# Causal attention with a token-ordered output projection, the mask inside VectorE's maximum, and the chunks of a head on other PSUM banks

## The chip, the cores and the metric

The kernel runs on one core of a Trainium2 chip. A core has a matrix engine, TensorE (PE in the profile), that writes to the PSUM memory; three engines for elementwise work, VectorE (DVE), ScalarE (ACT) and GpSimd (POOL); SyncE (SP), which here issues transfers; and DMA queues between the chip's large memory and the core's SBUF. Each engine runs an instruction stream of its own, and the streams meet at semaphores. The metric is the device time of one execution in microseconds (us); lower is better.

## The reference

One layer with a norm behind each of its two parts, in float32:

```python
# attention: T = 1024 tokens, M = 256 channels, H = 16 heads, D = 128
q, k = rope(x @ w_aq[h]), rope(x @ w_ak[h]); v = x @ w_av[h]
s = q @ k.T / D;  s = where(j > i, -1e30, s)        # causal
o = softmax(s) @ v
r = sum over h of o @ w_ao[h]
x = layernorm(x + r)
# mixture: 16 experts, the best 2 of each token, and a shared one
x = layernorm(x + moe(x))
```

The rotary product is `rope(y) = y * cos + swap(y) * sin`, where swap exchanges the two halves of a head's channels.

## The kernel before, in words

**Precision.** TensorE works on a reduced float32 type. Each operand is split into a high part (a copy in that type) and a low part (the rest), and a product is three matmuls: high by high, high by low, low by high (`three`, lines 80 to 82). ScalarE or VectorE makes the high part, VectorE or GpSimd the low one by a subtraction.

**Order.** `attention()` holds the first part and `experts()` the second. In each, every engine's program is written out by hand; no planner sets the order. `attend_walk` calls an engine's `step(f, p, fs, i)`: head 0 is written out, then a loop of three passes with four heads each (1 to 12), then heads 13 to 15, then three more steps for what is left of head 15. Here `f` is the head, `p` its pair, `fs` its place within the pass and `i` one of eight steps.

**A step.** Step `i` makes the scores of 128 queries (tile `i`) against the first (i+1) × 128 keys: `scores` on TensorE, three matmuls for each 512 keys (lines 634 to 637), in one of two score banks pairs `S_ps[i % 2]`. A fourth kind of matmul (line 638) adds the mask to the last 128 keys: an identity matrix in bf16 by a triangle of large negative numbers. VectorE takes the negated row maximum from PSUM (line 526), ScalarE the exponential with that maximum as its bias, from PSUM to `probs` in SBUF, with the row sums (line 447). The scores of step i wait until the exponential of step i−2 has read their bank (line 625).

**Turning.** TensorE transposes `probs` of tile (i−2) % 8 into two PSUM banks `turn`, up to four transposes a bank (line 655; so at steps 0 and 1 stand tiles 6 and 7 of the head before). ScalarE copies each to the high parts `PT_full` or `PT_diag` (line 438), VectorE subtracts for the low parts (line 539). Before a bank is reused TensorE waits for that low part (`turn_bank_free`).

**Values.** At step 6 the values of tiles 0 to 3 are formed, at step 2 those of tiles 4 to 7 of the head before: 12 or 24 matmuls into the bank `O_ps`, channels by tokens. They wait for the low part of the last turned tile:

```python
pe.wait_ge(turn_lo, turn_no(f, 7 if g == 0 else 3))
```

Ahead of them TensorE spreads the reciprocals of the row sums over the partitions: four transposes of a broadcast column (line 694). ScalarE copies those to `spread` (line 433), VectorE multiplies `O_ps` by it into `o_buf` (line 563), and two operations split `o_buf` into `OT` (lines 418 and 514).

**Chunks.** One more product stands in each step, between the scores and the turn, on a bank that is free then (`chunk_at`, `chunk_bank`). At even steps it is a half of the next head's queries or keys (`w_qk` by `xT`, six matmuls of 512 columns). At odd steps of odd heads it is a quarter of the next pair's values (12 matmuls of 256 columns), of even heads a quarter of the previous pair's output projection (six matmuls of 512 columns, channels by tokens), which VectorE adds to `r_acc` (line 495). Queries and keys are read by ScalarE to `flat` (line 407); VectorE multiplies `flat` by the cosines (line 484), SyncE's transfers swap the halves of `flat`, GpSimd multiplies by the sines and adds (lines 353, 357); ScalarE and GpSimd split the sum (lines 413, 338).

**The seam.** Behind the last step four chunks project the last pair. SyncE loads x anew, by tokens. `experts()` transposes `r_acc` back to tokens (`turn_back`, line 1296), VectorE adds x (line 1115), takes the statistics (line 1118) and normalizes (line 1132); meanwhile TensorE transposes the router's weights (line 1312).

Of the kernel before, what the change touches and what calls it, by code (L numbers as in the profile page):

```python
# [36 lines left out]
P = 128  # L37
# [21 lines left out]
TURNS = {0: [(0, 0, 0), (1, 1, 1)], 1: [(2, 2, 0), (3, 3, 1)], 2: [(5, 4, 0)], 3: [(6, 5, 0)],  # L59
         4: [(7, 6, 0)], 5: [(8, 7, 0)], 6: [(10, 8, 0), (11, 9, 1)], 7: [(12, 10, 0), (13, 11, 1)]}  # L60
SPREAD = {2: 4, 6: 9}
TURN_OF = {k: j for turns in TURNS.values() for k, j, _ in turns}
NEVENT, NTURN = 14, 12
LATE = 5
# [20 lines left out]
def event_no(f, k):  # L85

    if isinstance(f, int) and f <= 0:
        return max(0, k + 1 - LATE) if f == 0 else 0
    return NEVENT * f + k + 1 - LATE


def turn_no(f, j):

    if isinstance(f, int) and f <= 0:
        return max(0, j - 3) if f == 0 else 0
    return NTURN * f + j - 3
# [13 lines left out]
def rotation_no(f, i):  # L110

    return 4 * f + 5 + i // 2
# [15 lines left out]
def rotated_at(f, fs, i):  # L128


    at = f if isinstance(f, int) else 1
    if i % 2 or i == 0 and at == 0 or at >= H or at == H - 1 and i > 0:
        return None
    if i == 0:
        return "k1", fs % 2, rotation_no(f - 1, 6)
    return ["q0", "k0", "q1"][i // 2 - 1], (fs + 1) % 2, rotation_no(f, i - 2)


def chunk_at(f, p, fs, i):
# [4 lines left out]
    if at >= H - 1 or at == 0 and i % 2:  # L144
        return None
    kind = (["q0", "o00", "k0", "o10", "q1", "o01", "k1", "o11"] if fs % 2 == 0 else
            ["q0", "v0", "k0", "v1", "q1", "v2", "k1", "v3"])[i]
    number = 9 + i // 2 if at == 0 and isinstance(f, int) else 8 * f + 5 + i
    return kind, number, (4 * f + 1 + i // 2 if i % 2 else rotation_no(f, i)), 4 * p + 5 + i // 2


def attention(nc, ctx, x, wq, wk, wv, wo, cos_t, sin_t, rows_in, x_place, r_acc):
# [6 lines left out]
    xT = [sb("xT_hi", [P, MC, T], F32R), sb("xT_lo", [P, MC, T], F32R)]  # L159
    cos, sin = x_place[:, 0:T], x_place[:, T:2 * T]  # L160
    ident = sb("ident_a", [P, P])
    ident_b = sb("ident_b", [P, P], BF16)
# [3 lines left out]
    raw_o = sb("raw_o", [P, 2, M])  # L166
    w_qk = [[sb(f"w_qk{n}{s}", [P, 2, MC, D], F32R) for s in range(2)] for n in range(2)]
    w_v = [sb(f"w_v{n}", [P, MC, 2, D], F32R) for n in range(2)]
    w_o = [sb(f"w_o{n}", [P, 2, M], F32R) for n in range(2)]
# [1294 lines left out]
```

## Time and profile before

| | |
|---|---|
| median of three runs | 667.5 us (666.62 to 672.1) |
| the profiled execution | 668.19 us |
| its span in the profile | 666.4 us |
| mean granted clock of TensorE over the span | 0.948 |
| attention, first score maximum to last add | 32.6 to 522.2 us |

The profiled execution is one of its own, .7 us above the median; the span is its part between the first and the last instruction. A row of the timeline gives the start, the duration, the engine, the line in the kernel, the operation, the tile written and the tiles read, their shapes, and, in brackets, how long the engine had been idle and what released it. Matmuls are pipelined, so that one's duration reaches into the next ones: what a matmul costs TensorE is the distance from its start to the next start. A row with x4 holds four instructions in a row.

### The profile page before, as it was taken

Reading aid. Unit: us, or ns where it says so; the run is one execution under the profiler, and the core shown is the slowest. Engines: PE = TensorE matmul, PEld = TensorE weight load, DVE = VectorE, ACT = ScalarE, POOL = GpSimd, SP = SyncE. Lnnn points to the kernel's source line nnn. Section 1 sums busy time; section 2 is a strip of 40 time slices with the busy share of each in tenths; the row PEclk is TensorE's granted clock in tenths of the full one; section 3 lists DMA queues with packets and bytes.
Section 4 is the critical chain, followed back from the end, with each engine's and each line's share of the span. In section 5 each row is a group of like instructions: output and inputs, shape, how many; then the busy total and the mean of one; then the engine's idle time right before and its main releaser. Section 6 shows DMA issues by size and latency. Waiting matters only on the chain. (4 is left out here: it accounts for less than half of the span.)

```text
span 666.4 us, 12001 instructions
## 1 busy us (share of the span) xinstructions
PE 579.3 (87%) x3483; PEld 491.6 (74%) x3484; DVE 454.7 (68%) x864; ACT 376.1 (56%) x868; POOL 360.6 (54%) x296
## 2 busy tenths in 40 slices
PE   5699999999999999989999999999987567388940
PEld 4678888888788888868888888888765435278830
DVE  2767867686767768675768687786764777755546
ACT  2456657574655657555747565566654254546744
POOL 3376766666566567655666575565610106525552
PEclk9989999999999999999999999999999878779975
DMA  6332312231214213121322132211130326745533
GB/s 196 88 80 64 80 49 56 57 81 48 52 48 111 49 47 80 49 51 49 82 61 49 48 95 53 60 47 49 41 64 1 97 72 185 227 88 158 157 129 125
DMA packets 62892, 53.68 MB, mean 81 GB/s; under 512 B 13952, under 2 KB 52880, under 8 KB 62832
## 3 DMA queue, kind: packets, MB, share of 16 engines
q1 hardware_dynamic: 60576, 46.74, 27.3%
q0 software_dynamic: 2256, 6.17, 2.6%
q8 instruction: 34, 0.56, 0.4%
q14 instruction: 26, 0.21, 0.1%
HBM read 24.81 MB, written 11.30 MB: 54 GB/s over the span
## 5 line engine op out<-in xcount | busy, mean ns | idle before, releaser
L539 DVE TENSOR_TENSOR PT_diag<-turn,PT_diag 128x128 fp32r<-128x128 f32 (+3 forms) x128 | 61.8, 483 | 68.8 <-ACT PT_diag L438 68.6
L438 ACT ACTIVATE PT_diag<-turn 128x128 fp32r<-128x128 f32 (+3 forms) x128 | 56.0, 437 | 92.7 <-PE turn L655 92.7
L526 DVE TENSOR_REDUCE neg_max<-S 128x1 f32<-128x128 f32 (+7 forms) x128 | 95.3, 744 | 6.4 <-PE S L638 6.3
L338 POOL TENSOR_TENSOR QT<-rotated,QT 128x512 fp32r<-128x512 f32 x32 | 41.5, 1297 | 106.3 <-ACT QT L413 106.2
L447 ACT ACTIVATE probs<-S,neg_max 128x128 f32<-128x128 f32 (+7 forms) x128 | 95.4, 745 | 2.9 <-DVE neg_max L526 2.8
L484 DVE TENSOR_TENSOR rotated<-flat,x_place 128x512 f32<-128x512 f32 x64 | 62.0, 969 | 49.6 <-ACT flat L407 49.4
L353 POOL TENSOR_TENSOR swapped<-swapped,x_place 128x512 f32<-128x512 f32 x60 | 90.9, 1514 | 7.4 <-DMA swapped<-flat 7.4
L655 PE MATMUL turn<-ident_a,probs 128*128 128x128 f32 x576 | 87.5, 275 | 5.8 <-DVE PT_full L539 3.1
L634 PE MATMUL S<-KT,QT 128*128 128x512 f32 (+1 forms) x192 | 75.8, 395 | 9.8 <-ACT probs L447 8.3
L357 POOL TENSOR_TENSOR rotated<-rotated,swapped 128x512 f32<-128x512 f32 x60 | 78.1, 1302 | 8.6
L655 PEld LDWEIGHTS turn<-ident_a,probs 128*128 128x128 f32 x576 | 68.4, 141 | 14.6 <-ACT probs L447 3.0
L338 POOL TENSOR_TENSOR KT<-rotated,KT 128x512 fp32r<-128x512 f32 x32 | 43.9, 1373 | 54.4 <-ACT KT L413 54.4
L635 PE MATMUL S<-KT,QT 128*128 128x512 f32 (+1 forms) x192 | 64.3, 347 | 0.0
L407 ACT ACTIVATE flat<-C 128x512 f32<-128x512 f32 x46 | 27.5, 598 | 57.9 <-PE C L82 57.9
L637 PE MATMUL S<-KT,QT 128*128 128x512 f32 (+1 forms) x192 | 56.3, 348 | 0.0
L958 POOL DMA_INDIRECT rows_out<-out_rows,targets x31 | 29.6, 955 | 35.1 <-ACT out_rows L1049 34.8
L539 DVE TENSOR_TENSOR PT_full<-turn,PT_full 128x512 fp32r<-128x512 f32 x64 | 43.6, 681 | 6.5 <-ACT PT_full L438 6.5
L634 PEld LDWEIGHTS S<-KT,QT 128*128 128x128 f32 x192 | 37.5, 195 | 14.0 <-POOL KT L338 5.4
L438 ACT ACTIVATE PT_full<-turn 128x512 fp32r<-128x512 f32 x64 | 38.3, 598 | 16.2 <-PE turn L655 14.9
L80 PE MATMUL C<-xT_hi,w_qk 128*128 128x512 f32 x92 | 41.2, 447 | 3.1 <-DVE xT_lo L475 3.1
L82 PE MATMUL O<-PT_diag,V 128*128 128x512 f32 (+3 forms) x128 | 41.4, 323 | 0.0
L81 PE MATMUL O<-PT_diag,V 128*128 128x512 f32 (+3 forms) x128 | 41.2, 322 | 0.0
(272 smaller groups left out, 1660.4 us busy)
## 6 DMA issues: line engine op xcount, KB each, us to landing
swapped<-flat SPq DMA_DIRECT2D x128, 128.0 KB, 2.3
x_rows<-rows_in SPq DMA_DIRECT2D x31, 128.0 KB, 2.1
rows_in<-zero_row SPq DMA_DIRECT2D x15, 256.0 KB, 2.9
raw_qk<-L_attn_w_aq SPq DMA_DIRECT2D x16, 128.0 KB, 2.3
raw_qk<-L_attn_w_ak SPq DMA_DIRECT2D x16, 128.0 KB, 2.3
raw_v<-L_attn_w_av SPq DMA_DIRECT2D x16, 128.0 KB, 2.4
raw_o<-L_attn_w_ao SPq DMA_DIRECT2D x8, 256.0 KB, 2.9
raw<-L_ffn_Wu SPq DMA_DIRECT2D x16, 128.0 KB, 2.6
```

The source lines that it names most:

```text
L338: nc.gpsimd.tensor_tensor(lo, raw, hi.bitcast(F32), ALU.subtract).then_inc(ready, 1)
L353: nc.gpsimd.tensor_tensor(swapped[slot][:], swapped[slot][:], sin[:, half * W:(half + 1) * W], ALU.mult).then_inc(sin_done, 1)
L357: nc.gpsimd.tensor_tensor(rotated[slot][:], rotated[slot][:], swapped[slot][:], ALU.add).then_inc(rope_sum, 1)
L438: nc.scalar.activation(out, turn_ps[k % 2][:, 0:n * P].rearrange("p (a b) -> p a b", a=n), ACT.Copy).then_inc(turn_hi, 1)
L447: nc.scalar.activation(probs[:, i % 4, 0:w], S_ps[i % 2][:, 0:w], ACT.Exp, bias=neg_max[:, i:i + 1], accum_out=row_sum[:, i:i + 1]).then_i ...
L484: nc.vector.tensor_tensor(rotated[slot][:], flat[slot][:], cos[:, half * W:(half + 1) * W], ALU.mult).then_inc(cos_done, 1)
L526: nc.vector.tensor_reduce(neg_max[:, i:i + 1], S_ps[i % 2][:, 0:(i + 1) * P], AX.X, ALU.max, negate=True).then_inc(max_ready, 1)
L539: nc.vector.tensor_tensor(turned_place(1, (i - 2) % NT, part)[0], turn_ps[k % 2][:, 0:n * P].rearrange("p (a b) -> p a b", a=n), hi.bitcas ...
L634: pe.matmul(S_ps[i % 2][:, a:b], q[0], KT[0][s][:, a:b], start=True, stop=False)
L635: pe.matmul(S_ps[i % 2][:, a:b], q[0], KT[1][s][:, a:b], start=False, stop=False)
L637: pe.matmul(S_ps[i % 2][:, a:b], q[1], KT[0][s][:, a:b], start=False, stop=b < w)
L655: ins = pe.transpose(turn_ps[k % 2][:, a * P:(a + 1) * P], probs[:, tile % 4, kt * P:(kt + 1) * P], ident[:])
```

## The change

**The mask** becomes an operand of VectorE: `mask` is now 128 × 1024, zeros with the triangle in its last 128 columns. One instruction (line 533 of the new kernel) writes the negated sum of scores and mask to `probs` in SBUF and accumulates its minimum, the negated maximum. The exponential reads and writes `probs` in place, with a scale of −1. The mask matmul is gone, and the scores of step i wait for the maximum of step i−2 and not for its exponential. In the loop heads a MEMSET of one column stands ahead of each such instruction.

**The reciprocals** are no longer spread: their transposes, the copies to `spread` and the product into `o_buf` are gone, and `OT` is split from `O_ps` as it stands. The output projection is turned round, tokens by channels, in four chunks of six matmuls with 256 columns for each head, and VectorE applies the reciprocal as a scalar per partition while it adds a chunk to `r_acc` (two instructions of 256 columns, line 498). `r_acc` is now token by channel, and starts as x itself. So the transposes back, the adds of x, the reload of x and two of the four chunks at the end are gone.

**The chunks** get new places: q0, k0, q1 and k1 at steps 0, 1, 3 and 7; two value chunks at steps 3 and 4 of every head up to 13; the four output chunks at steps 0, 1, 4 and 5. At step 2 no chunk is left, and at step 5 the turn stands ahead of the output chunk. The cosine product reads the chunk from PSUM and no longer `flat` in SBUF, and `rotated` has four buffers. Weights of the output projection are loaded and split by head.

```diff
-TURNS = {0: [(0, 0, 0), (1, 1, 1)], 1: [(2, 2, 0), (3, 3, 1)], 2: [(5, 4, 0)], 3: [(6, 5, 0)],
...
-SPREAD = {2: 4, 6: 9}
...
+TURNS = {0: [(0, 0), (1, 1)], 1: [(2, 0), (3, 1)], 2: [(4, 0)], 3: [(5, 0)],
+         4: [(6, 0)], 5: [(7, 0)], 6: [(8, 0), (9, 1)], 7: [(10, 0), (11, 1)]}
...
+PROJECTED = {0: "q0", 1: "k0", 3: "q1", 7: "k1"}
...
+VALUES = {3: 0, 4: 1}
+PROJECTED_OUT = {0: 0, 1: 1, 4: 2, 5: 3}
...
-    mask = sb("mask", [P, P], BF16)
+    mask = sb("mask", [P, T], BF16)
...
-    rotated = [sb(f"rotated{s}", [P, W]) for s in range(2)]
+    rotated = [sb(f"rotated{s}", [P, W]) for s in range(4)]
...
+    def qk_bank(i):
+        return {0: S_ps[0][:, W:T], 3: S_ps[1][:, W:T]}.get(i, C_ps[:])
+
+    def o_bank(i):
+        return {1: S_ps[1][:, W:T], 5: C_ps[:]}.get(i, O_ps[:])
...
+        def high_out(f, g):
+            act.wait_ge(values_full, 2 * f + g + 1)
+            nc.scalar.activation(OT[0][:, g * W:(g + 1) * W], O_ps[:], ACT.Copy).then_inc(o_hi, 1)
...
-                nc.scalar.activation(probs[:, i % 4, 0:w], S_ps[i % 2][:, 0:w], ACT.Exp,
+                nc.scalar.activation(probs[:, i % 4, 0:w], probs[:, i % 4, 0:w], ACT.Exp, scale=-1.0,
...
-                nc.vector.tensor_tensor(rotated[slot][:], flat[slot][:], cos[:, half * W:(half + 1) * W],
-                                        ALU.mult).then_inc(cos_done, 1)
...
+            dve.wait_ge(flat_ready, number)
+            need(dve, roped, number - 4)
+            nc.vector.scalar_tensor_tensor(dst[:], bank, 1.0 / D if kind[0] == "q" else 1.0,
+                                           cos[:, half * W:(half + 1) * W], ALU.mult, ALU.mult
+                                           ).then_inc(cos_done, 1)
...
+        def add_out(c, bank, number):
+            dve.wait_ge(o_full, number)
+            for a in range(2):
+                t = 2 * c + a
+                ins = nc.vector.scalar_tensor_tensor(r_acc[:, t], bank[:, a * M:(a + 1) * M], recip[:, t:t + 1],
+                                                     r_acc[:, t], ALU.mult, ALU.add)
+            ins.then_inc(o_added, 1)
...
-                nc.vector.tensor_reduce(neg_max[:, i:i + 1], S_ps[i % 2][:, 0:(i + 1) * P], AX.X, ALU.max,
-                                        negate=True).then_inc(max_ready, 1)
+                if not isinstance(f, int):
+                    nc.vector.memset(gate[:, i:i + 1], 0.0)
+                w = (i + 1) * P
+                nc.vector.tensor_tensor_reduce(out=probs[:, i % 4, 0:w], in0=S_ps[i % 2][:, 0:w],
+                                               in1=mask[:, T - w:T], scale=-1.0, scalar=-MASKED,
+                                               op0=ALU.add, op1=ALU.min, accum_out=neg_max[:, i:i + 1]
+                                               ).then_inc(max_ready, 1)
...
-                nc.vector.tensor_tensor(o_buf[:], O_ps[:], spread[:], ALU.mult).then_inc(o_scaled, 1)
...
+        def project_out(c, bank, slot):
+            for a in range(2):
+                t = 2 * c + a
+                ins = three(pe, bank[:, a * M:(a + 1) * M], [OT[b][:, t * P:(t + 1) * P] for b in range(2)],
+                            [w_o[b][slot][:] for b in range(2)], True, True)
+            ins.then_inc(o_full, 1)
...
-            need(pe, probs_ready, NT * f + i - 1)
+            need(pe, max_ready, NT * f + i - 1)
...
-            pe.matmul(S_ps[i % 2][:, w - P:w], ident_b[:], mask[:], start=False, stop=True
-                      ).then_inc(scores_full, 1)
...
-                    ins = pe.transpose(turn_ps[k % 2][:, a * P:(a + 1) * P], col.to_broadcast([P, P]), ident[:])
...
+            if turning and i == 5:
+                pe.wait_ge(probs_ready, NT * f + i - 1)
+                turn(f, fs, tile, TURNS[i][0][0], 0)
...
-        for n in range(4):
-            kind = ["o00", "o10", "o01", "o11"][n]
...
+        pe.wait_ge(o_parted, 2 * H)
+        project_out(2, C_ps[:], (H - 1) % 2)
+        project_out(3, S_ps[0][:, W:T], (H - 1) % 2)
...
-                ordered(nc.vector.tensor_tensor(x1[:, both, 0:M], banks[b][:].rearrange("p (t m) -> p t m", m=M),
-                                                x1[:, both, 0:M], ALU.add))
...
-        turn_back(r_acc, r_turned, False)
```

TensorE from the turn of tile 7 (the end of step 1, of head f−1) to the values of step 2, in a loop head; before:

```order
L655 MATMUL turn<-ident_a,probs 128x128 x4
L75 REGISTER_ALU
L655 MATMUL turn<-ident_a,probs 128x128 x4
L75 REGISTER_ALU
L634 MATMUL S<-KT,QT 128x384
L635 MATMUL S<-KT,QT 128x384
L637 MATMUL S<-KT,QT 128x384
L638 MATMUL S<-mask,ident_b 128x128
L670 ISA
L80 MATMUL C<-xT_hi,w_qk 128x512
...
L694 MATMUL turn<-ident_a,recip 128x128 x4
L75 REGISTER_ALU
L80 MATMUL O<-PT_full,V 128x512
```

and now:

```order
L681 MATMUL turn<-ident_a,probs 128x128 x4
L73 REGISTER_ALU
L681 MATMUL turn<-ident_a,probs 128x128 x4
L73 REGISTER_ALU
L664 MATMUL S<-KT,QT 128x384
L665 MATMUL S<-KT,QT 128x384
L667 MATMUL S<-KT,QT 128x384
L73 REGISTER_ALU
L78 MATMUL O<-PT_full,V 128x512
```

The chunk of queries or keys, the mask and the reciprocals' transposes between the turn and the values are gone; the three score matmuls stay.

VectorE at step 1 of a loop head, from the maximum of tile 1 to the reciprocals behind the low parts of tile 7; before:

```order
L526 TENSOR_REDUCE neg_max<-S 128x1
L488 ISA
L489 TENSOR_TENSOR V<-S,V 128x512
L537 REGISTER_ALU
L539 TENSOR_TENSOR PT_full<-turn,PT_full 128x4x128
L537 REGISTER_ALU
L539 TENSOR_TENSOR PT_diag<-turn,PT_diag 128x4x128
L518 ISA
L519 RECIPROCAL recip<-row_sum 128x4
```

and now:

```order
L531 MEMSET gate 128x1
L533 ISA probs,neg_max<-S,mask 128x256
L533 ISA neg_max 128x1
L481 REGISTER_ALU
L73 REGISTER_ALU
L483 SCALAR_TENSOR_TENSOR rotated<-C,x_place 128x512
L495 REGISTER_ALU
L498 SCALAR_TENSOR_TENSOR r_acc<-S,recip,r_acc 128x256 x2
L554 REGISTER_ALU
L556 TENSOR_TENSOR PT_full<-turn,PT_full 128x4x128
L556 TENSOR_TENSOR PT_diag<-turn,PT_diag 128x4x128
L522 ISA
```

The maximum has become two instructions with a MEMSET ahead, and in place of one operation of 512 columns (a value low here, an add in the other heads) a cosine product and two adds stand between it and the low parts of tile 7.

## Rows read from the trace of the kernel before

**Rows 1.** The page: busy us (share of the span) and instructions of each engine.

```profile
PE 579.3 (87%) x3483; PEld 491.6 (74%) x3484; DVE 454.7 (68%) x864; ACT 376.1 (56%) x868; POOL 360.6 (54%) x296
```

**Rows 2.** Windows, one head: length, busy us per engine, granted clock, DMA share, GB/s.

```profile
236.00:266.00 30.00, 30.00 (x197) 26.28 (x196) 21.97 (x37) 19.35 (x45) 19.87 (x15) 1.00 0.28 70
```

**Rows 3.** Timeline of VectorE: the first maximum of two heads in a row.

```profile
236.46 0.28 DVE L526 TENSOR_REDUCE neg_max<-S 128x1 f32<-128x128 f32 x1
...
266.49 0.28 DVE L526 TENSOR_REDUCE neg_max<-S 128x1 f32<-128x128 f32 x1
```

**Rows 4.** Timeline of TensorE: a mask matmul and the chunk behind it.

```profile
217.93 0.23 PE L638 MATMUL S<-mask,ident_b 128*128 128x128 bf16 x1
...
218.28 0.40 PE L81 MATMUL S<-OT,w_o 128*128 128x512 f32 x1
218.52 0.40 PE L82 MATMUL S<-OT,w_o 128*128 128x512 f32 x1
```

**Rows 5.** Timeline of TensorE: reciprocals' transposes and the second matmul behind them.

```profile
212.03 0.60 PE L694 MATMUL turn<-ident_a,recip 128*128 128x128 f32 x4
...
212.70 0.40 PE L81 MATMUL O<-PT_full,V 128*128 128x512 f32 x1
```

**Rows 6.** Timeline of TensorE: matmuls of 256 columns.

```profile
203.04 0.28 PE L81 MATMUL C<-w_v,xT_hi 128*128 128x256 f32 x1
203.16 0.28 PE L82 MATMUL C<-w_v,xT_lo 128*128 128x256 f32 x1
```

**Rows 7.** Timeline of TensorE: turn of tile 7 and the scores behind it.

```profile
209.12 1.03 PE L655 MATMUL turn<-ident_a,probs 128*128 128x128 f32 x8
209.91 0.42 PE L634 MATMUL S<-KT,QT 128*128 128x384 f32 x1
...
210.52 0.23 PE L638 MATMUL S<-mask,ident_b 128*128 128x128 bf16 x1
```

**Rows 8.** Timeline of VectorE in the same head, steps 1 and 2.

```profile
210.41 0.68 DVE L539 TENSOR_TENSOR PT_full<-turn,PT_full 128x512 fp32r<-128x512 f32 x1
211.00 0.69 DVE L539 TENSOR_TENSOR PT_diag<-turn,PT_diag 128x512 fp32r<-128x512 f32 x1
211.60 0.17 DVE L519 RECIPROCAL recip<-row_sum 128x4 f32<-128x4 f32 x1
...
217.74 0.29 DVE L539 TENSOR_TENSOR PT_diag<-turn,PT_diag 128x128 fp32r<-128x128 f32 x1 [3.79 <-ACT PT_diag L438]
```

**Rows 9.** Timeline of TensorE in head 15, steps 1 and 2.

```profile
484.11 1.06 PE L655 MATMUL turn<-ident_a,probs 128*128 128x128 f32 x8 [0.75 <-ACT probs L447]
...
486.92 0.62 PE L694 MATMUL turn<-ident_a,recip 128*128 128x128 f32 x4 [1.15 <-DVE recip L519]
```

**Rows 10.** Timeline: a chunk's last matmul and the cosine product of that chunk.

```profile
221.91 0.40 PE L82 MATMUL C<-xT_hi,w_qk 128*128 128x512 f32 x1
...
222.99 0.86 DVE L484 TENSOR_TENSOR rotated<-flat,x_place 128x512 f32<-128x512 f32 x1 [0.61 <-ACT flat L407]
```

**Rows 11.** Groups by form: line, engine, operation, count; busy us, mean ns; idle before.

```profile
L526 DVE TENSOR_REDUCE neg_max<-S 128x1 f32<-128x1024 f32 x16 | 19.6, 1225 | 3.2 <-PE S L638 3.2
L539 DVE TENSOR_TENSOR PT_full<-turn,PT_full 128x512 fp32r<-128x512 f32 x64 | 43.6, 681 | 6.5 <-ACT PT_full L438 6.5
L539 DVE TENSOR_TENSOR PT_diag<-turn,PT_diag 128x256 fp32r<-128x256 f32 x32 | 13.1, 409 | 0.0
L519 DVE RECIPROCAL recip<-row_sum 128x4 f32<-128x4 f32 x32 | 5.4, 169 | 0.0
L1271 DVE SCALAR_TENSOR_TENSOR r_acc<-xa,share,r_acc 128x256 f32<-128x256 f32 x8 | 4.4, 549 | 3.3 <-POOL r_acc L962 3.3
```

**Rows 12.** Timeline of VectorE from the last product to the first normalized rows.

```profile
515.97 0.69 DVE L563 TENSOR_TENSOR o_buf<-O,spread 128x512 f32<-128x512 f32 x1 [5.41 <-PE O L82]
...
521.47 0.69 DVE L495 TENSOR_TENSOR r_acc<-S,r_acc 128x512 f32<-128x512 f32 x1 [0.67 <-PE S L82]
524.15 0.69 DVE L1115 TENSOR_TENSOR x_place<-U,x_place 128x512 f32<-128x512 f32 x1 [1.99 <-PE U L1296]
...
529.06 1.38 DVE L1132 TENSOR_SCALAR x_place<-x_place,mean_var,small 128x256 f32<-128x256 f32 x4
```

**Rows 13.** Timeline of TensorE: transposes of the router's weights.

```profile
525.85 0.29 PE L1312 MATMUL Y<-ident_f,rw 16*128 16x16 f32 x2 [0.43 <-DMA bias<-L_ffn_router_bias]
```

More of the change, by code:

```diff
@@ L362, in low_rotated @@
             bufs = QT if kind[0] == "q" else KT
-            low(rotated["qk".index(kind[0])][:], bufs[0][dst][:, cols], bufs[1][dst][:, cols],
+            low(rotated[KINDS.index(kind)][:], bufs[0][dst][:, cols], bufs[1][dst][:, cols],
                 rope_hi, number, roped)
@@ new lines, in project, with values_of @@
+                ins = three(pe, bank, [w_qk[a][slot][:, n, c] for a in range(2)],
+                            [xT[a][:, c, w * W:(w + 1) * W] for a in range(2)], c == 0, c == 1)
+            ins.then_inc(qk_full, 1)
+        def values_of(v, bank):
+            for a in range(2):
+                t = 2 * v + a
+                for c in range(2):
+                    ins = three(pe, bank[:, a * M:(a + 1) * M],
+                                [xT[b][:, c, t * P:(t + 1) * P] for b in range(2)],
+                                [w_v[b][:, c].rearrange("p a b -> p (a b)") for b in range(2)],
+                                c == 0, c == 1)
+            ins.then_inc(v_full, 1)
@@ L686, in step @@
-            g, turning, tile = valued_at(at, i), turned_at(at, i), (i - 2) % NT
-            if g is not None:
-                k, n = SPREAD[i], 2 * f + 1 - g
-                turn_bank_free(f, k)
-                pe.wait_ge(recip_ready, n)
-                for a in range(GT):
-                    col = recip[:, g * GT + a:g * GT + a + 1]
-                    ins = pe.transpose(turn_ps[k % 2][:, a * P:(a + 1) * P], col.to_broadcast([P, P]), ident[:])
-                ins.then_inc(turn_full, 1)
@@ new lines, in step @@
+            if qk:
+                if i == 1:
+                    chunk_read(rotation_no(f, "k0") - 2)
+                if i == 3:
+                    need(pe, o_added, 4 * f - 2)
+                if i == 7 and at > 0:
+                    pe.wait_ge(o_added, 4 * f)
+                if i == 7 and at == 0:
+                    pe.wait_ge(values_lo, 6)
+                pe.wait_ge(qk_split, f + 2)
+                project(qk[0], qk_bank(i), (fs + 1) % 2)
+            if o:
+                if i == 5 and at < H - 2:
+                    pe.wait_ge(values_lo, 2 * f + 6)
+                if i == 5 and at >= H - 2:
+                    chunk_read(4 * (H - 1) - 2 if at == H - 2 else 4 * H)
+                pe.wait_ge(o_split, f)
+                pe.wait_ge(o_parted, 2 * f - 1 + i // 4)
+                project_out(o[0], o_bank(i), (fs - 1) % 2)
@@ L698, in step @@
+            if v and i == 4:
+                pe.wait_ge(values_lo, 2 * f + 5)
+                pe.wait_ge(v_split, p + 2)
+                values_of(v[0], C_ps[:])
+            if turning and i != 5:
                 pe.wait_ge(probs_ready, NT * f + i - 1)
```

405 lines of the change are left out of this document (174 added, 231 removed).

## The prediction

> **What bounds the kernel now.** I read the engine totals first, then the slices, then windows over single heads, then timelines of TensorE and VectorE in one head, and the groups by form for prices. TensorE is busy 87% of the span, and no other engine more than 68% [rows 1]. In a window of one head in the middle it is busy 30.00 of 30.00 us at the full granted clock, while VectorE is busy 21.97, ScalarE 19.35 and GpSimd 19.87 [rows 2]. Two heads start 30.03 us apart [rows 3]. So in the loop TensorE's own instructions set the time: what leaves TensorE is gained, unless a wait takes its place, and VectorE has some 8 us a head to spare, though not at every place. Two stretches are chains of small steps instead: the last values with the output projection behind them, and the start of the second part, up to the normalized rows.
>
> **What leaves TensorE.** Matmuls overlap, so I price by distances between starts. The mask matmul starts at 217.93, the matmul two places on at 218.28; that takes .35 us for one full matmul of .23 or .24 (218.28 to 218.52), so a mask costs .12 [rows 4]. Eight a head are .96. The four transposes of reciprocals take from 212.03, with the first matmul behind them, to 212.70: .67 less .23 is .44 [rows 5], twice a head .88. The output projection goes from 12 matmuls of 512 columns a head (average of two heads) to 24 of 256; one of those starts every .12 us [rows 6], so 24 × .12 less 12 × .23 is +.12. Net per head: −.96 −.88 +.12 = −1.72, a period of 28.31 us if nothing waits.
>
> **The wait that appears.** Before, a query/key chunk and the reciprocals' transposes stand at step 2 between the turn of tile 7 and the values that need its low half, 1.40 plus .35 us of work. The change leaves only the scores there. From the start of the turn to the end of the scores is .79 + .61 (209.12 to 209.91; to the mask at 210.52) = 1.40 us [rows 7]. The low half of tile 7 is ready at 211.00 + .69, 2.57 us after the turn began [rows 8]. Even with VectorE's queue as it is, TensorE would wait 1.17 us where it waited nothing. Head 15 shows the same wait already: 1.15 us ahead of its reciprocals' transposes, after a turn that began at 484.11 [rows 9].
>
> VectorE's queue also gets more in front of those lows: in place of one add of 512 (or a V low), the fused maximum's second instruction, the cosine product of k0 and two adds of 256. In the trace a cosine product begins 1.08 us after the start of its chunk's last matmul (221.91 to 222.99) [rows 10]. In the new order an output chunk of six matmuls, .72, stands between k0's end and the turn, so k0's last matmul starts .95 ahead of the turn and the product starts .13 behind the turn's start. Start to start a 512 operation of VectorE takes .59 to .60 [rows 8], and one of 256 columns .33 (409 ns [rows 11] less the .09 by which neighbours overlap [rows 8]). So: .13 + .60 + 2 × .33 + 2 × .60 + .09 = 2.68, a wait of 1.28. Bounds: 1.17, if ScalarE's halves still come last; with each duration in full and .17 for the accumulator's instruction, as for a small reciprocal [rows 11], .17 + .13 + .68 + .82 + 1.36 = 3.16, a wait of 1.76. A three-operand add of 256 with all operands in SBUF takes 549 ns [rows 11], .26 more for two. I take **1.35**, nearest to start-to-start, since the distances come from this very queue. The period is 28.31 + 1.35 = 29.66, −.37 a head.
>
> Here the rows contradict a rule. One low runs from 210.41 for .68, to 211.09, and the next begins at 211.00 [rows 8]: they overlap by .09. The Trainium skill, "VectorE: DVE Perf Modes", section "The DRAIN you can't avoid", says that the next VectorE operation does not start until the pipeline of the one before is empty. By that rule full durations count, the wait is 1.76 and the time 661.9 rather than 656.3; the rows here side against it.
>
> **The rest of VectorE.** Per head the change adds at most eight adds of 256 (8 × .41), eight accumulator instructions and eight MEMSETs (16 × .17 [rows 11]), 6.0 us, and removes two output products and two adds of 512, 4 × .68 = 2.7. 21.97 + 3.3 = 25.3, under 28.3. The fused maximum I price as the reduction (1225 ns for 1024 columns [rows 11]): lower bound that; upper bound in rival B. Its new output in SBUF lets the score bank go before the exponential, which only relaxes a wait (scores now wait for the maximum alone). At step 2 VectorE sits idle 3.79 us today [rows 8], so the later products have room. The smallest other margin I find, placing the new order by these distances, is .3 us: the values at step 6 behind the low of tile 3. Whatever the cosine product gains or loses with its source in PSUM falls into VectorE's spare time, but for the one of k0 priced above: 0. Four `rotated` buffers, weights loaded by head and moved lows on GpSimd and SyncE stand beside 10 us of GpSimd idle per head [rows 2]: 0; without that cover a late sum would stop scores, one 1.3 us add at most.
>
> **The ends.**
> - Heads 1 to 14: 14 × (−1.72 + 1.35) = −5.2.
> - V chunks move from odd heads to all heads up to 13: head 14 loses two of its average (2 × 12 × .12 = −2.9), head 0 gets two (+2.9), and loses eight masks (.96) and one set of transposes (.44): +1.5.
> - Head 15 gains four projection chunks (4 × 6 × .12 = +2.9), loses 1.84, and two of the chunks fall into waits like the 1.15 [rows 9]: 0.
> - Tail: the last product starts at 515.97 today and the fourth add ends at 521.47 + .69 [rows 12], 6.2 us. After: one copy .60, one low .68, two chunks .72 each, two adds .41 each, handoffs: 3.7. The values start .44 earlier; chunk adds ahead cost .3. Together −2.6.
> - Start of the second part: the sixteen transposes back and four adds of .69 go. The first half's normalization starts at 529.06 today [rows 12]; it can start after the router transposes (525.85 + .29 [rows 13]) and the chain of small operations, some 1.4 us: 527.6, −1.5. The second half loses two adds, less what already overlaps: −1.2. Together −2.7.
>
> **Sum**: −5.2 −2.9 +1.5 +0 −2.6 −2.7 = −11.9. The profiled execution took 668.19 (span 666.4); that gives 656.3. It lies .7 above the median shown, 667.5, so I say 656.
>
> **Rivals.**
> A. *The wait is covered*: the lows come earlier than I place them, or the wait overlaps one that I do not see, and TensorE keeps all it saved. Against it stand the 1.17 that the present queue gives and the 1.15 of head 15. 668.19 − 24.1 − 6.7 = 637.4. Chance .06.
> B. *VectorE becomes the bound* (slower): the fused maximum runs at half the rate of a reduction. From 256 to 512 columns a two-operand operation grows by 681 − 409 ns, 1.06 ns an element [rows 11]; a head has 4608 columns of scores, so half rate adds 4.9 us to VectorE: 25.3 less .09 for some 19 operations that overlap a neighbour is 23.6, and 23.6 + 4.9 = 28.5, and about 3 us of the 3.79 in which it stands at step 2 cannot be filled: 31.3 a head. 668.19 + 14 × 1.27 − 6.7 = 679. It decides from about 1.7 us for 1024 columns, against 1225 ns of the reduction. For it speaks that no row of this trace has a two-operand operation that also accumulates. Against it stands that all two-operand rows with one PSUM operand run at the reduction's rate. Chance .13. The Trainium skill, "DVE: opcode table, instruction layouts, handler registers and perf-mode slots", section "Datapath and trigger behaviour", tells of a built-in scan at half throughput and of a stage that reads its own last result without bubbles; a running minimum could be built either way, and no row here shows which.
> C. *VectorE's queue is later*: durations in full and slower adds, wait 1.75: +.40 × 14 = 5.6, 662, up to 666 with 549 ns adds. The rows at .59 speak against it. Chance .22. The rule on the pipeline cited above would bring this about.
> D. *The gain of the ends is swallowed*, since the router waits for a transfer [rows 13] that keeps its time: −6.7 shrinks to about −1.4, 661.6. Chance .08.
>
> **Numbers.** My forecast has .51. Differences within 1% (660.8 to 674.2) can't be told from none here. Faster: forecast and A, .57. Same: C and D, .30. Slower: B, .13. The range runs from 647, half of the wait covered, to 670, C and D together (667) with one more wait of .2 a head; A and B, .19, lie outside.
>
> **What would show it.** On TensorE, each loop head should have one idle stretch of 1.2 to 1.8 us ahead of the values of step 2, released by the low half of tile 7, and none above .3 elsewhere; the period should be 29.7. If VectorE's fused maximum of 1024 columns takes over 1.7 us, B is right; if no idle time stands there, A is. From the last values to the last add should be 3.7 us, and the first normalization should begin some 1.5 us sooner behind it. I am wrong if score matmuls wait for VectorE's maximum, or the token-ordered chunks wait for a bank.

## The result: slower by 4%, and the profile after

The changed kernel takes 698.08 us (689.94 to 700.77), the kernel before 668.38 beside it: a ratio of 1.0392, with a 95% interval from 1.0338 to 1.0445. The run of 700.77 lies over 1.5% above the fastest of its four and counts as a slow one; the ratio goes by the other three (median 696.89), and so do the differences to the changed kernel below. I had forecast 656, with a range up to 670. The profiled execution took 696.89 us with a span of 695.1.

The page of the changed kernel, busy us of each engine, against [rows 1]:

```profile
PE 567.3 (82%) x3403; PEld 497.8 (72%) x3404; DVE 445.6 (64%) x1156; ACT 364.3 (52%) x836; POOL 339.5 (49%) x301
```

TensorE has 80 matmuls and transposes fewer on record and 12 us less work, but its share fell from 87% to 82%. No engine took over as the bound: VectorE is busy less than before. The time went into waits. Windows over three heads of the loop (length; busy us of PE, PEld, DVE, ACT, POOL; granted clock; DMA share; GB/s), against [rows 2]:

```profile
57.49:90.82 33.33, 30.45 (x182) 26.86 (x181) 22.60 (x58) 17.84 (x41) 17.48 (x14) 0.95 0.24 61
90.82:122.95 32.13, 28.80 (x182) 25.63 (x181) 21.70 (x57) 17.75 (x41) 18.73 (x15) 1.00 0.21 54
258.72:289.59 30.87, 28.63 (x182) 25.63 (x181) 21.74 (x59) 17.76 (x41) 17.34 (x14) 1.00 0.25 65
```

Three heads of the same program take 33.33, 32.13 and 30.87 us where 29.66 was forecast. All three wait at step 2, the first two also at step 6, and in the first the granted clock is .95. Step 2 of the first, TensorE, against [rows 7]:

```profile
61.39 1.04 PE L681 MATMUL turn<-ident_a,probs 128*128 128x128 f32 x8
...
62.62 0.34 PE L667 MATMUL S<-KT,QT 128*128 128x384 f32 x1
65.19 0.47 PE L78 MATMUL O<-PT_full,V 128*128 128x512 f32 x1 [2.23 <-DVE PT_diag L556]
...
66.19 0.39 PE L79 MATMUL O<-PT_full,V 128*128 128x512 f32 x1
66.41 0.45 PE L80 MATMUL O<-PT_full,V 128*128 128x512 f32 x1
66.66 0.63 PE L78 MATMUL O<-PT_full,V 128*128 128x512 f32 x1
67.09 0.63 PE L79 MATMUL O<-PT_full,V 128*128 128x512 f32 x1
...
69.65 0.57 PE L79 MATMUL O<-PT_diag,V 128*128 128x512 f32 x1
70.05 0.39 PE L80 MATMUL O<-PT_diag,V 128*128 128x512 f32 x1
```

The wait that I forecast stands at its place and is released by what I named, the low part of tile 7, but it is 2.4 us (62.62 to 65.19, less .18 for the last score matmul) and not 1.35. What I did not see at all comes behind it. From 66.66 to 69.65 matmuls of 512 columns start .43 apart, not .23; a window over that stretch shows the lower of the two clock levels, 1.2 GHz:

```profile
66.66:69.65 2.99, 2.99 (x9) 2.34 (x8) 0.00 (x0) 0.00 (x0) 2.38 (x2) 0.50 0.00 0
```

VectorE, ScalarE and GpSimd in the same place (three excerpts of the timeline) show why the low part is late:

```profile
62.37 0.69 DVE L483 SCALAR_TENSOR_TENSOR rotated<-C,x_place 128x512 f32<-128x512 f32 x1 [0.99 <-ACT flat L405]
62.98 0.87 DVE L498 SCALAR_TENSOR_TENSOR r_acc<-S,recip,r_acc 128x256 f32<-128x256 f32 x2
63.76 0.68 DVE L556 TENSOR_TENSOR PT_full<-turn,PT_full 128x512 fp32r<-128x512 f32 x1
64.36 0.68 DVE L556 TENSOR_TENSOR PT_diag<-turn,PT_diag 128x512 fp32r<-128x512 f32 x1
```

```profile
61.65 0.60 ACT L405 ACTIVATE flat<-C 128x512 f32<-128x512 f32 x1 [1.46 <-POOL rotated L360]
```

```profile
60.33 1.29 POOL L360 TENSOR_TENSOR rotated<-rotated,swapped 128x512 f32<-128x512 f32 x1
```

VectorE works its queue off in order. The cosine product of k0 stands ahead of the low parts; it waits for ScalarE's copy of k0 into `flat`, and that copy for GpSimd's sum of the chunk before (k1), which ends at 61.62. So the product begins .98 us behind the turn's start (61.39), not .13. The copy from which the .13 was taken [rows 10] had waited for its chunk alone:

```profile
222.35 0.60 ACT L407 ACTIVATE flat<-C 128x512 f32<-128x512 f32 x1 [1.44 <-PE C L82]
```

The product reads the chunk in PSUM and needs nothing of `flat`; it waits for the copy because `dve.wait_ge(flat_ready, number)` stands ahead of it (line 481), so that one count frees the bank for both readers. No run lets it wait for the chunk alone.

At step 6, VectorE, GpSimd and TensorE:

```profile
80.39 1.56 DVE L504 CAST w_qk<-raw_qk 128x512 fp32r<-128x512 f32 x1
81.88 0.95 DVE L533 CUSTOM_DVE_ANT_0 probs<-S,mask 128x768 f32<-128x768 f32 x1
...
82.76 0.68 DVE L556 TENSOR_TENSOR PT_diag<-turn,PT_diag 128x512 fp32r<-128x512 f32 x1
```

```profile
80.38 1.29 POOL L360 TENSOR_TENSOR rotated<-rotated,swapped 128x512 f32<-128x512 f32 x1
```

```profile
83.50 0.50 PE L78 MATMUL O<-PT_diag,V 128*128 128x512 f32 x1 [0.65 <-DVE PT_diag L556]
```

A cast of the query/key weights began less than .02 us behind the start of a GpSimd operation and took 1.56 us, and the low part of tile 3 behind it was late. By form (busy us, mean ns), this cast before (no GpSimd operation ran beside it in 14 of 15 cases, and it took .41 or .42 us in each of them), the same after, and the pieces of the fused maximum:

```profile
L500 DVE CAST w_qk<-raw_qk 128x512 fp32r<-128x512 f32 x15 | 6.8, 454 | 0.0
```

```profile
L504 DVE CAST w_qk<-raw_qk 128x512 fp32r<-128x512 f32 x15 | 18.8, 1254 | 0.0
L498 DVE SCALAR_TENSOR_TENSOR r_acc<-O,recip,r_acc 128x256 f32<-128x256 f32 x62 | 27.0, 477 | 0.4 <-PE O L80 0.3
L533 DVE CUSTOM_DVE_ANT_0 probs<-S,mask 128x1024 f32<-128x1024 f32 x16 | 19.5, 1219 | 8.0 <-issue 4.8 <-PE S L667 3.2
L533 DVE DVE_READ_ACCUMULATOR2_ANT neg_max<- 128x1 f32 x128 | 10.5, 82 | 0.0
```

The fused maximum takes 1219 ns for 1024 columns, the reduction took 1225 [rows 11]: rival B's half rate is not there. Its second instruction costs 82 ns.

The time by stretches, from the trace of both; the parts of heads 1 to 14 are summed from distances between starts:

| stretch | before | after | forecast difference | measured |
|---|---|---|---|---|
| up to the first maximum | 32.59 | 29.07 | 0 | −3.5 |
| head 0 | 21.57 | 28.42 | +1.5 | +6.9 |
| heads 1 to 14 | 427.9 | 460.5 | −8.1 | +32.6 |
| head 15 to the last add | 40.1 | 37.3 | −2.6 | −2.8 |
| the rest of the span | 144.2 | 139.9 | −2.7 | −4.4 |

| in heads 1 to 14 | forecast | measured |
|---|---|---|
| work that left TensorE | −24.1 | −21.8 (30.03 to 28.47 a head: 30.87 less the wait of 2.40) |
| value chunks that left head 14 | −2.9 | −2.9 |
| wait at step 2 | +18.9 | +33.4 |
| wait at step 6, ten heads | 0 | +8.3 |
| lower clock, heads without a loop edge | 0 | +9.9 |
| heads at the loop's edges (4, 5, 8, 9) | 0 | +5.6 |

Head 0 has one long wait, TensorE for the value weights of the second pair, that GpSimd splits:

```profile
38.63 0.55 PE L78 MATMUL C<-w_v,xT_hi 128*128 128x256 f32 x1 [6.92 <-POOL w_v L341]
```

### The profile page after: what moved, and what is told of

Same layout as the page of the kernel before. It is cut to its first block and busy times, and to the rows that moved or that the text cites. A ratio compares the mean times of both kernels' runs of the same rounds, so it can differ in the third digit from the quotient of the medians.

```text
span 695.1 us, 12004 instructions
## 1 busy us (share of the span) xinstructions
PE 567.3 (82%) x3403; PEld 497.8 (72%) x3404; DVE 445.6 (64%) x1156; ACT 364.3 (52%) x836; POOL 339.5 (49%) x301
## 5 line engine op out<-in xcount | busy, mean ns | idle before, releaser
L356 POOL TENSOR_TENSOR swapped<-swapped,x_place 128x512 f32<-128x512 f32 x60 | 77.3, 1289 | 97.9 <-DMA swapped<-flat 96.9
L447 ACT ACTIVATE probs<-probs,neg_max 128x128 f32<-128x128 f32 (+7 forms) x128 | 99.4, 777 | 22.5 <-DVE neg_max L533 22.5
L533 DVE CUSTOM_DVE_ANT_0 probs<-S,mask 128x128 f32<-128x128 f32 (+7 forms) x128 | 96.1, 750 | 8.0 <-issue 4.8
L681 PEld LDWEIGHTS turn<-ident_a,probs 128*128 128x128 f32 x576 | 69.8, 142 | 7.8 <-issue 1.2
L341 POOL TENSOR_TENSOR KT<-rotated,KT 128x512 fp32r<-128x512 f32 x32 | 41.3, 1290 | 54.0 <-ACT KT L416 53.8
L78 PE MATMUL O<-PT_full,V 128*128 128x512 f32 x64 | 29.6, 463 | 34.1 <-DVE PT_diag L556 34.1
L78 PE MATMUL O<-PT_diag,V 128*128 128x512 f32 (+3 forms) x128 | 41.8, 326 | 7.3 <-DVE PT_diag L556 7.3
L983 POOL DMA_INDIRECT rows_out<-out_rows,targets x31 | 29.7, 959 | 33.7 <-ACT out_rows L1074 33.4
L78 PEld LDWEIGHTS O<-PT_full,V 128*128 128x128 f32 x64 | 13.5, 211 | 41.1 <-issue 37.1
L79 PE MATMUL O<-PT_diag,V 128*128 128x512 f32 (+3 forms) x128 | 41.7, 325 | 0.0
L80 PE MATMUL O<-PT_diag,V 128*128 128x512 f32 (+3 forms) x128 | 41.3, 323 | 0.0
```

Source lines behind the costliest of these rows:

```text
L78: eng.matmul(out, a[0], b[0], start=start, stop=False)
L341: nc.gpsimd.tensor_tensor(lo, raw, hi.bitcast(F32), ALU.subtract).then_inc(ready, 1)
L356: nc.gpsimd.tensor_tensor(swapped[slot][:], swapped[slot][:], sin[:, half * W:(half + 1) * W], ALU.mult).then_inc(sin_done, 1)
L447: nc.scalar.activation(probs[:, i % 4, 0:w], probs[:, i % 4, 0:w], ACT.Exp, scale=-1.0, bias=neg_max[:, i:i + 1], accum_out=row_sum[:, i:i ...
L533: nc.vector.tensor_tensor_reduce(out=probs[:, i % 4, 0:w], in0=S_ps[i % 2][:, 0:w], in1=mask[:, T - w:T], scale=-1.0, scalar=-MASKED, op0= ...
L681: ins = pe.transpose(turn_ps[k % 2][:, a * P:(a + 1) * P], probs[:, tile % 4, kt * P:(kt + 1) * P], ident[:])
```

## The experiments

All times are medians beside runs of the kernel before (669.0 us for the first eight rows, 670.4 for the last three); the ratio is to that kernel, with its 95% interval.

| run | time, us | ratio | interval |
|---|---|---|---|
| copy_early | 677.87 | 1.0127 | 1.0045 to 1.0209 |
| k0_step2 | 658.66 | 0.9844 | 0.9799 to 0.9889 |
| fill | 688.35 | 1.0288 | 1.0240 to 1.0335 |
| cast_step2 | 681.91 | 1.0185 | 1.0117 to 1.0253 |
| mask_alone | 669.29 | 0.9994 | 0.9961 to 1.0027 |
| wv_early | 689.26 | 1.0328 | 1.0278 to 1.0378 |
| k0_cast_wv | 648.23 | 0.9680 | 0.9641 to 0.9719 |
| k0_cast_wv_adds | 642.44 | 0.9589 | 0.9531 to 0.9647 |
| mask_cast | 655.12 | 0.9763 | 0.9722 to 0.9805 |
| copy_early_adds | 670.20 | 1.0015 | 0.9980 to 1.0049 |
| best_early | 644.77 | 0.9627 | 0.9599 to 0.9654 |

### The wait at step 2: copy_early and copy_early_adds

```diff
-    swapped = [sb(f"swapped{s}", [P, W]) for s in range(2)]
+    swapped = [sb(f"swapped{s}", [P, W]) for s in range(4)]
...
-                act.wait_ge(rope_sum, number - 2)
+                act.wait_ge(sin_done, number - 2)
...
```

> ScalarE's copy of a chunk to flat waits for GpSimd's sine product of the chunk before it in that buffer, and not for the sum behind it (swapped gets four buffers for that). Theory Q (VectorE's queue): in the changed kernel the cosine product of k0 begins .98 us after the start of the turn of tile 7, because it waits for that copy and the copy for GpSimd; everything behind it in VectorE's queue, the low parts of tile 7 too, is late by that. Then the product should begin some .15 to .3 after the turn's start, TensorE's wait at step 2 fall from 2.4 to 1.6 us, and 14 heads gain 11 us: about 686 against 697. Rival L (the low parts are late by their own work, the two adds and the two lows): the wait stays at 2.2 or more and the time at 694 to 697.

VectorE and TensorE in the same place as above:

```profile
64.66 0.69 DVE L485 SCALAR_TENSOR_TENSOR rotated<-C,x_place 128x512 f32<-128x512 f32 x1 [0.30 <-ACT flat L407]
```

```profile
64.36 1.03 PE L683 MATMUL turn<-ident_a,probs 128*128 128x128 f32 x8
...
67.47 0.47 PE L78 MATMUL O<-PT_full,V 128*128 128x512 f32 x1 [1.54 <-DVE PT_diag L558]
```

The product begins .30 behind the turn's start, and the wait falls to 1.70 (2.07 in some heads). Theory Q holds, rival L falls. The gain, 19 us, is more than the 11 I gave it. Of the 19.7 us by which heads 1 to 14 are shorter in the two profiled executions the wait accounts for 8.8; the lower clock appears in one head without a loop edge instead of six, some 8 us.

The second run keeps the early copy, leaves k0 where it is and takes the adds out of the way.

```diff
-            if o and i < GT + 1:
+            if o and i == GT:
                 dve.wait_ge(recip_ready, 2 * f - 1 + o[0] // 2)
                 add_out(o[0], o_bank(i), o[1])
...
+            if o and i < 2:
+                dve.wait_ge(recip_ready, 2 * f - 1)
+                add_out(o[0], o_bank(i), o[1])
...
```

> The changed kernel with the early copy (wait of 1.70 at step 2, 677.9) and with the adds of the output chunks of steps 0 and 1 behind the low parts. k0 stays at step 1. Theory Q: the two adds, .78 us, are the next piece of that wait; it falls to the floor that ScalarE's halves set, 1.2 to 1.3 us, and the time by 14 x .45 = 6 to about 671. Rival: ScalarE's copy of k0 and its halves set the wait already; it stays at 1.6 to 1.7 and the time at 677.

```profile
61.40 1.03 PE L686 MATMUL turn<-ident_a,probs 128*128 128x128 f32 x8
...
64.10 0.47 PE L78 MATMUL O<-PT_full,V 128*128 128x512 f32 x1 [1.14 <-DVE PT_diag L558]
```

```profile
62.66 0.69 DVE L558 TENSOR_TENSOR PT_full<-turn,PT_full 128x512 fp32r<-128x512 f32 x1 [0.28 <-ACT PT_full L440]
63.27 0.68 DVE L558 TENSOR_TENSOR PT_diag<-turn,PT_diag 128x512 fp32r<-128x512 f32 x1
```

The wait is 1.30 in all fourteen heads, and now VectorE waits for ScalarE's half. So the 2.40 consist of 1.30 that comes from the order of the change itself (only the .61 us of scores stands between the turn of tile 7 and the values; with a chunk there, in k0_step2 below, it goes), some .40 for the two adds, and .70 for the late copy. With 1.30 left, and the waits at step 6 and in head 0 still there, the kernel stands level with the one before (1.0015).

### The clock: fill

```diff
+            if g == 1 and at < H:
+                ...
+                for _ in range(8):
+                    pe.matmul(S_ps[0][:, W:T], w_qk[0][fs % 2][:, 0, 0], xT[0][:, 0, 0:W], start=True, stop=True)
```

> Eight more matmuls of 512 columns, whose result nobody reads, stand ahead of the values of step 2, 1.85 us by the distance of .231 between starts, less than the 2.4 us that TensorE waits there. Nothing else changes, and the values still wait for the same low part. Theory C (the clock falls because TensorE stood idle): the granted clock stays at 1.00 in all heads of the loop, and the 11 to 14 us of matmuls at twice their distance go: 683 to 686. Rival D (it falls from the work done): the same or more stretches at the lower clock, 697 to 700.

The first head of the loop, windows and TensorE:

```profile
57.69:88.58 30.89, 30.57 (x190) 27.20 (x189) 21.31 (x59) 17.87 (x41) 17.53 (x14) 1.00 0.26 66
```

```profile
63.03 2.02 PE L697 MATMUL S<-xT_hi,w_qk 128*128 128x512 f32 x8
65.37 0.47 PE L78 MATMUL O<-PT_full,V 128*128 128x512 f32 x1 [0.32 <-DVE PT_diag L556]
```

The kernel does more work, the values start as late in the head as before (7.68 us behind its first maximum, 7.70 before), and it is 8.5 us faster by the medians (I had expected 11 to 14), 13.4 by the two profiled spans; the 9.9 of the table above lies between. The granted clock is 1.00 in this head and in all others away from the loop's edges, and no stretch at .43 between matmuls is left in them. So the clock fell for the idle time ahead, not for the work. The Trainium skill, "TensorE: Matmul & The Clock Gate", section "Part 1: The HAM clock gate", says that the throttled state is the default and that activity releases it; this run agrees. The idle time alone does not tell in which head the clock falls: the head that begins at 90.82 waited longer (2.77) and kept 1.00.

### The order: k0_step2

```diff
-PROJECTED = {0: "q0", 1: "k0", 3: "q1", 7: "k1"}
-ROTATED = {1: "k1", 2: "q0", 3: "k0", 5: "q1"}
+PROJECTED = {0: "q0", 2: "k0", 3: "q1", 7: "k1"}
+ROTATED = {1: "k1", 2: "q0", 4: "k0", 5: "q1"}
...
```

> The k0 chunk goes back to step 2, between the scores and the values (its high and low parts are made one step later too). Theory Q with C (the granted clock falls because TensorE stood idle just before): the chunk covers 1.4 us and leaves VectorE's queue ahead of the low parts, so that the wait at step 2 is under .4 us, the stretches at the lower clock go, and heads take 29 to 29.5 us: 697 - 14 x (2.1 + .8) = about 656. Rival M (the wait moves): the values chunk of step 3, which needs the same bank, or the scores of the next head wait instead, and the time stays above 680. Rival D (the clock falls from the denser work itself): the wait goes, but windows of a head still show a granted clock of .95, 665 to 670.

```profile
56.35:86.39 30.04, 29.25 (x184) 25.90 (x183) 22.68 (x58) 18.06 (x43) 17.25 (x14) 1.00 0.27 69
```

```profile
89.24 1.12 PE L681 MATMUL turn<-ident_a,probs 128*128 128x128 f32 x8 [0.43 <-DVE PT_full L556]
...
92.13 0.47 PE L78 MATMUL O<-PT_full,V 128*128 128x512 f32 x1
```

One chunk moved by one step turns a loss of 4% into a gain of 1.6%. The values of step 2 no longer wait, and the clock stays at 1.00 in all heads away from the loop's edges; rivals M and D fall. A small wait did move, some .6 us a head: the turn of tile 7 itself now comes too early for its bank, whose low part (tile 6) stands behind two adds.

### Step 6 and head 0: cast_step2 and wv_early

```diff
-            if i == 4 and at + 2 < H:
-                high_qk(f + 2, p + 1, fs % 2)
...
+            if i == 2 and at + 2 < H:
+                high_qk(f + 2, p + 1, fs % 2)
             if turned_at(at, i):
```

> VectorE's cast of the query/key weights moves from the end of step 4, ahead of the maximum of tile 5, to step 2, where VectorE stands idle for over 6 us. Theory W (the wait of .85 us ahead of the values of step 6, in ten of fourteen heads, comes from this cast of 1.2 to 1.6 us in front of the low part of tile 3): that wait falls under .2 and the time to about 689. Rival: the wait comes from the value chunk's low part, which waits for ScalarE (.74 us) at step 4, and stays.

The values of step 6 in the first head of the loop, TensorE:

```profile
82.68 0.47 PE L78 MATMUL O<-PT_diag,V 128*128 128x512 f32 x1
```

The wait at step 6 is gone in all heads. The cast itself takes .42 to 1.50 us in its new place, but nothing behind it is awaited there. The kernel is 15 us faster, and 8.3 are due to that wait; in the profiled execution the lower clock also cost less (7.4 against 9.9 away from the edges) and so did the edges (9.8 above 28.47 and the waits, against 13.1). Runs of the changed kernel alone differ by 9.3 us, so I put only the first part down to the cast.

```diff
-            if i == 1 and at == 0:
-                low_v(1)
+            if i == 0 and at == 0:
+                low_v(1)
             if qk:
                 rotate(*qk)
```

> The changed kernel with one edit: in head 0 GpSimd splits the value weights of the second pair ahead of the sine product of step 0, and not behind the products of steps 0 and 1. Theory H (head 0 waits 6.9 us because these weights, needed now at step 3 of head 0 and before at step 1 of head 1, stand behind 5.3 us of rotary work on GpSimd): the wait falls under 1.5 us and the time by 5 to 6.5, to about 691. Rival: the weights' transfer or VectorE's cast comes as late, and the time stays at 695 to 698.

GpSimd and TensorE:

```profile
31.24 1.28 POOL L341 TENSOR_TENSOR w_v<-raw_v,w_v 128x512 fp32r<-128x512 f32 x1 [1.08 <-DVE w_v L508]
```

```profile
37.50 0.38 PE L78 MATMUL C<-w_v,xT_hi 128*128 128x256 f32 x1 [0.58 <-DVE V L489]
```

The split runs at 31.24, not 37.23, the wait of 6.92 for it is gone (.58 are left, for a low part of values), and head 0 goes from 28.42 to 21.26 us, against 21.57 before the change. The median fell by 7.6.

### The mask by itself: mask_alone and mask_cast

The diff of the first is that of the change for VectorE's maximum, the exponential and the mask matmul, applied to the kernel before and nothing else.

> The kernel before with one part of the change alone: the mask goes into VectorE's maximum, which writes the masked, negated scores to probs; the exponential works in place, the scores wait for the maximum, and the mask matmul is gone. Chunks, reciprocals and projection stay as before. By the prediction's price, .12 us a mask, eight a head and sixteen heads: -15 us, 653 to 655 against 668, and a period of 29.1 us with TensorE still always busy. Rival: VectorE's longer queue (a second instruction and a MEMSET with each maximum) makes TensorE wait for the low parts, and the gain is under 8 us.

No gain at all. By the price of the prediction 15 us should have gone. TensorE did lose its masks, but it waits ahead of the reciprocals' transposes of step 2:

```profile
213.74 0.62 PE L699 MATMUL turn<-ident_a,recip 128*128 128x128 f32 x4 [1.09 <-DVE recip L520]
```

VectorE and GpSimd at step 0 of that head, and of the same head before the change:

```profile
209.94 1.42 DVE L505 CAST w_v<-raw_v 128x512 fp32r<-128x512 f32 x1
```

```profile
209.80 1.28 POOL L339 TENSOR_TENSOR KT<-rotated,KT 128x512 fp32r<-128x512 f32 x1 [1.40 <-ACT KT L414]
```

```profile
209.14 0.42 DVE L504 CAST w_v<-raw_v 128x512 fp32r<-128x512 f32 x1
```

```profile
209.16 1.54 POOL L338 TENSOR_TENSOR KT<-rotated,KT 128x512 fp32r<-128x512 f32 x1 [1.60 <-ACT KT L413]
```

Before, the cast began .02 us ahead of GpSimd's operation and took .42, and GpSimd took 1.54 instead of 1.28. Now it begins .14 behind it and takes 1.42. In these rows the one that comes second pays. The Trainium skill, "SBUF — State Buffer", section "Who interferes with whom", says that a VectorE copy or cast in a two-port mode and a GpSimd instruction share a port pair under an exclusive lock, that the first to issue holds it for the whole instruction and the other blocks. The rows agree on who pays: the cast behind GpSimd ends .28 us after GpSimd's operation (211.36 and 211.08). Why GpSimd, when second, lost only .26 us to a cast of .42 they do not show, nor in which mode the cast runs.

```diff
-            if i == 0 and fs % 2 == 0 and at // 2 + 1 < H // 2:
+            if i == 2 and fs % 2 == 0 and at // 2 + 1 < H // 2:
                 dve.wait_ge(chunk_full, 8 if at == 0 else 16 * p + 4)
                 high_v(p + 1)
...
-            if i == 1 and fs % 2 == 1:
+            if i == 3 and fs % 2 == 1:
                 low_o(p)
...
```

> The kernel before with the mask inside the maximum, and with VectorE's casts of the value and output weights moved from step 0 to step 2, where VectorE is idle (GpSimd's low parts of them from step 1 to step 3). Theory P: with the mask alone the cast at step 0 began at 209.94, inside a GpSimd operation that ran from 209.80, and took 1.42 us where the kernel before had it begin .02 us ahead of that operation and take .42; the low parts of tile 7 came a microsecond later, and TensorE lost in a wait of 1.26 us per head what the masks had saved. Then without a cast there the wait goes, the period falls from 30.5 to 29.2, and the time to about 655. Rival A: the accumulator's instruction and the MEMSET made the queue late; the wait stays over .8 and the time at 665 to 669.

```profile
230.44:259.79 29.35, 29.35 (x190) 26.25 (x189) 22.93 (x54) 19.77 (x45) 19.77 (x15) 1.00 0.28 71
```

TensorE is busy in the whole window again, with 29.23 to 29.45 a head away from the loop's edges, against 30.03 before. Theory P holds. Masks and casts moved together here, and no run moves the casts alone; but before, TensorE was busy without a break in these heads [rows 2], one excepted (30.21 of 30.99 us, from 421.07), so there was hardly a wait that moved casts could take away. That leaves the mask part at .6 to .8 us a head, where .96 was forecast; the whole kernel is 15.3 us faster (13.6 by the profiled spans).

### Together: k0_cast_wv, k0_cast_wv_adds and best_early

> Three edits at once on the changed kernel: the k0 chunk at step 2, VectorE's cast of the query/key weights at step 2, and the early split of the value weights in head 0. If the causes found add up, it saves against the run with k0 at step 2 alone (658.7) what that still shows: .85 in nine heads (7 to 8 us) and 3.7 in head 0: about 647 to 649. If one of them only uncovers another wait: 652 to 659.

648.23, within the 647 to 649 that the causes give if they add up.

> The same three edits, and VectorE adds the output chunks of steps 0 and 1 behind the low parts of those steps, not ahead of them. With k0 at step 2 TensorE waits .59 us in eleven heads at step 1, where the turn of tile 7 needs the bank whose low part (tile 6) stands behind two adds of .39 each in VectorE's queue. If these adds are the cause, the wait goes: 6 us less than the run before it in this list, about 642. If the adds then hold up the reuse of their banks or the values of step 2, no gain.

```profile
83.25:112.00 28.75, 28.73 (x182) 25.59 (x181) 21.28 (x58) 17.75 (x41) 18.75 (x15) 1.00 0.23 61
```

642.44, 4.1% faster than the kernel before. TensorE is busy 28.73 of 28.75 us at the full clock. The edits are those shown above.

> The fastest version so far (k0 and casts at step 2, early split of value weights, adds behind the low parts: 642.4), with the early copy besides. If copies still hold something up: 638 to 641. If, as its trace shows, TensorE no longer waits inside the heads: the same time within 2 us.

644.77, beside 642.44 without the early copy; the intervals of the two ratios overlap. No gain from the copy shows, and inside the heads away from the loop's edges TensorE waits for nothing any more.

## Why the prediction was wrong, step by step

- **What bounds the kernel**: right for the kernel before, and for the repaired order, where the period without waits is 28.7 (28.31 forecast). In the changed kernel itself waits set it: TensorE is busy 28.63 of 30.87 us in the best of the three heads shown. The clause "unless a wait takes its place" carried the result.
- **What leaves TensorE**: the mechanism held, the size was off by a tenth: 30.03 to 28.47 a head, −1.56 and not −1.72. The masks were priced at .96 and are worth .6 to .8 (mask_cast), which is enough to account for it.
- **The wait at step 2**: its place and its releaser were right, and its floor nearly so (1.17 forecast if ScalarE's halves come last, 1.30 measured once they do). The term that failed is the start of the queue: "the product starts .13 behind the turn's start" took the distance from a cosine product of before, whose copy waited for nothing but its chunk. In the new order the copy of k0 comes earlier than GpSimd's sum of k1, which has to free `flat`. I had put GpSimd's moved work down as standing beside 10 us of idle time, at 0, and a late sum as a danger to scores. It was late, and it stopped VectorE's queue. With .98 for .13 the sum of 1.28 gains .85; the adds took .39 and not .33, .12 for two, and a handoff of .15 us between the low part's end (65.04) and TensorE (65.19) was left out: 2.40, where 1.35 was taken.
- **The rule weighed against the rows**: start to start was the right price, .61, .39 and .60 in the rows above. But the section of the Trainium skill that the prediction sets against them ("VectorE: DVE Perf Modes", "The DRAIN you can't avoid") also says: "A next op that is not held starts earlier". So the rows do not contradict it, and its reading as full durations, 1.76, was not the only one.
- **The rest of VectorE**: "25.3, under 28.3" was too high (21.7 measured), on the right side of the bound, and beside the point. A margin of .3 us at step 6 could not stand a cast that takes 1.0 us longer or more when it falls behind a GpSimd operation; "none above .3 elsewhere" failed there, with .57 to .72. A cosine product of .86 with two operands in SBUF [rows 10], where .68 is what a low part with one in PSUM takes [rows 8], should have made me look.
- **The clock**: left out of the sum. I priced a wait at its length. Here 2.4 to 2.7 us of wait were followed by some 3 us at half clock in six of the nine heads away from the loop's edges.
- **Head 0**: +1.5 forecast, +6.9 measured. I counted the matmuls of the two value chunks and not where their weights come from: GpSimd's split had been due at step 1 of head 1 and was now due at step 3 of head 0, behind 5.3 us of rotary work.
- **The ends**: right in the sums. Head 15 and the tail −2.8 (−2.6), though the tail alone takes 4.1 us and not 3.7, and head 15 gave the rest; the start of the second part −1.7 and −1.3 for its two halves (−1.5 and −1.2). The other −1.4 of the rest of the span I can't place. Rival D's transfer, the router's bias, does end last there now, but early enough to leave the gain.
- **The rivals**: the result lies beyond C, the rival of a later VectorE queue. The queue was later, but by its start, not by C's full durations and slower adds. It cost 14.5 us more than forecast in 14 heads, where C had 5.6, and the clock, step 6 and the long wait of head 0, for which the sum had nothing, came on top. B, the only rival that ended slower, is refuted by 1219 ns.

What stays open: the heads at the loop's edges cost 5.6 us more than before, part of it at the lower clock, part idle time of TensorE for which the profile names no releaser. Why the clock falls in some heads after such a wait and not in others is not shown. The part of the change that turns the output projection round has no run of its own. The time up to the first maximum, 3.5 us less here, ranges from 29.0 to 32.2 us over versions with the same instructions there, so I put nothing down to the change.

## What to carry to other kernels

When work leaves the engine that is the bound, ask at each place what that work had covered: a chunk was taken from between two dependent steps, and the 1.3 us that it hid came out, whatever the sum of instructions says. Price an operation in an in-order queue by what it waits for in the new order, not by its distance in the old one; an operation whose result nobody needs soon must not stand ahead of one that is awaited. Here moving one chunk, one cast, one split of weights and two adds turned +4% into −4%.

## What the runs showed that I had not expected

- A wait of TensorE can cost more than itself: 2.40 us of idle time, then, in six heads of nine, 512-column matmuls .43 us apart for 3 us at a granted clock of .50; eight useless matmuls in that wait made the kernel 8.5 us faster.
- A cast of 512 columns in SBUF takes .41 to .42 us alone or just ahead of a GpSimd operation, and 1.42 to 1.56 when it begins up to .14 us behind the start of one; a shift of .16 us in a head's order (from .02 ahead to .14 behind) decided over 1 us, and with it over all that the removed masks had gained.
- The fused masked minimum over 1024 columns, one operand in PSUM, one in SBUF and an output to SBUF, takes as long as a plain reduction from PSUM (1219 against 1225 ns), plus 82 ns for the accumulator.
